# K and the attention output transposed by DMAs, weight pieces held apart from them, and early x transposed in two banks

## The diff under test

K is turned by four DMAs per block (one feature tile of 512 tokens each) from KF into new buffers KT, and the output of chunks 0 to 27 by one DMA per chunk straight into YB, where VectorE multiplies it by the gate in place; `ktr` goes, and `ytr` stays for the last four chunks. In the SyncE queue the order per chunk becomes: load of x, store of y, turn of K, turn of y, turn of x. GpSimd asks for a weight piece only after a named transposing DMA has landed, and SyncE waits for that piece before it turns K. Chunks 4 and 5 of x are loaded ahead of the end of the gate weights' load and turned inside the gate groups of block 0; early turned x goes through bank 3 and a second bank in alternation. Cut to its core:

```diff
+    KT = [sb(f"KT{i}", 4 * FH, BF16, pj_region(2 * i, 2 * i + 2)) for i in range(2)]
+    KTL = sb("KTL", 4 * FH, BF16, pj_region(14, 16))
...
+    def xtbank(c):
+        return bank[3 if c % 2 == 0 else {1: 6, 3: 6, 5: 7, 7: 4}[c]].bitcast(BF16)
+    def ktok(s):
+        return KTL if s == NS - 1 else KT[s % 2]
+    def yturned(c):
+        return c < NCH - 4
+    EARLY = list(range(16)) + [18, 19]
+    ASKED = [0]
+    for k in range(4 * (NS - 1)):
+        ASKED.append(min(ASKED[-1] + ((1, 2, 1, 2)[k % 4] if k >= 4 * (NS - 2)
+                                      else (1, 0, 1, 0)[k % 4]), len(EARLY)))
+    def piece_sem(n):
+        return (d_fc + d_pj)[n]
 # TensorE
-        def ktr(c):
-            kf = tok(KF[c // 4 % 2], c, 4)
-            for k in range(4):
-                m = e.transpose(TB[:, k * P:(k + 1) * P], kf[:, k, :], identb)
-            m.then_inc(p_kt, 1)
...
             qkg(0, "g", i)
-        xt(4)
-        e.wait_ge(v_xr, 5)
-        xt(5)
+            if i == 1:
+                xt(4)
+            if i == 2:
+                e.wait_ge(v_kf, 3)
+                xt(5)
         e.wait_ge(v_xr, 6)
         for j in range(4):
             bank_free(gnum(1, "q", j))
             qkg(1, "q", j, 0, 2 * CH)
-        xt(6)
-        e.wait_ge(v_xr, 7)
+            if j == 2:
+                xt(6)
+        e.wait_ge(a_th, 2)
         xt(7)
...
-                if ca:
-                    e.wait_ge(v_yb, ca)
-                ktr(ca)
...
                 e.wait_ge(v_yn, ca + 1)
+                e.wait_ge(v_k2, ca + 1)
                 state(ca)
-                e.wait_ge(v_k2, ca + 1)
-                ytr(ca)
+                if not yturned(ca):
+                    e.wait_ge(v_yb, ca)
+                    ytr(ca)
 # VectorE
         def k2(c):
-            e.tensor_tensor(out=tiles(K2[c % 2], H, DKH), in0=tiles(TB, H, DKH),
+            s, lo = c // 4, c % 4 * FH
+            if c % 4 == 0:
+                for i in range(4):
+                    e.wait_ge(d_kt[i], 16 * (s + 1))
+            if c >= 2:
+                e.wait_ge(p_st, c - 1)
+            e.tensor_tensor(out=tiles(K2[c % 2], H, DKH), in0=tiles(ktok(s)[:, lo:lo + FH], H, DKH),
...
-                k2(ca)
                 att(ca)
...
+                if ca and yturned(ca - 1):
+                    ybm(ca - 1)
+                k2(ca)
...
-                ybm(ca)
+                if not yturned(ca):
+                    ybm(ca)
 # GpSimd
-                if npiece < min(16, (ca + 1) * 2 // 3):
-                    fload(npiece)
-                    npiece += 1
                 qgm(ca + 1)
+                if ASKED[ca] < ASKED[ca + 1]:
+                    if 8 < cn <= NCH:
+                        e.wait_ge(d_xt[(cn - 1) % 2], 16 * ((cn - 9) // 2 + 1))
+                    elif ca:
+                        e.wait_ge(d_yt[(ca - 1) % 2], 16 * ((ca - 1) // 2 + 1))
+                for n in EARLY[ASKED[ca]:ASKED[ca + 1]]:
+                    fload(n)
 # SyncE
+        def kturn(s, i):
+            e.wait_ge(v_kf, 4 * s + i + 1)
+            if s >= 2 and i == 0:
+                e.wait_ge(v_k2, 4 * (s - 1))
+            e.dma_start_transpose(
+                out=ktok(s)[:].rearrange("p (c x) -> p c x", x=FH)[:, :, i * P:(i + 1) * P],
+                in_=KF[s % 2][:, i * SW:(i + 1) * SW]).then_inc(d_kt[i], 16)
+        def yturn(c):
+            e.wait_ge(v_yn, c + 1)
+            if c >= 2:
+                e.wait_ge(d_ys[c % 2], 16 * (c // 2))
+            e.dma_start_transpose(out=tiles(YB[c % 2], 4), in_=YN[c % 2][:]
+                                  ).then_inc(d_yt[c % 2], 16)
...
-        e.wait_ge(d_wt["wg"][0], 16)
-        for c in range(4, 8):
+        e.wait_ge(d_wt["wv"][1], 16)
+        for c in range(4, 6):
             xload(c)
+        e.wait_ge(d_xb[1], 32)
+        for c in range(6, 8):
+            xload(c)
+        e.wait_ge(d_xb[3], 32)
+        for i in range(4):
+            kturn(0, i)
...
-                if c - 3 < NCH:
-                    xturn(c - 3)
-                if i == 0 and 1 < s < NS:
+                ca = 4 * (s - 1) + i
+                if i == 1 and 1 < s < NS:
                     xstore(s)
-                ystore(4 * (s - 1) + i)
+                if ca and yturned(ca - 1):
+                    ystore(ca - 1)
+                if s < NS:
+                    if ASKED[ca] < ASKED[ca + 1]:
+                        e.wait_ge(piece_sem(EARLY[ASKED[ca + 1] - 1]), 16)
+                    kturn(s, i)
+                    yturn(ca)
+                    if c - 3 < NCH:
+                        xturn(c - 3)
+                else:
+                    ystore(ca)
```

More of the change, by code:

```diff
@@ L153, in build_program @@
     d_xt = [sem(f"d_xt{i}") for i in range(2)]
+    d_kt = [sem(f"d_kt{i}") for i in range(4)]
+    d_yt = [sem(f"d_yt{i}") for i in range(2)]
     d_xl, d_yl = sem("d_xl"), sem("d_yl")
@@ L156, in build_program @@
     d_out = [sem(f"d_out{i}") for i in range(3)]
-    p_xt, p_kt, p_sc, p_ca, p_g, p_o, p_st, p_yt, p_lg = [
-        sem("p_" + n) for n in ("xt", "kt", "sc", "ca", "g", "o", "st", "yt", "lg")]
+    p_xt, p_sc, p_ca, p_g, p_o, p_st, p_yt, p_lg = [
+        sem("p_" + n) for n in ("xt", "sc", "ca", "g", "o", "st", "yt", "lg")]
     v_bn, v_xr, v_k2, v_at, v_qf, v_kf, v_dn, v_rc, v_yn, v_sb, v_yb, v_su, v_nl = [
@@ L245, in xt @@
         def xt(c):
+            tb = xtbank(c)
             e.wait_ge(*xn_ready(c))
             for k in range(8):
-                m = e.transpose(TB[:, k * P:(k + 1) * P], XN[c % 2][:, k * P:(k + 1) * P],
+                m = e.transpose(tb[:, k * P:(k + 1) * P], XN[c % 2][:, k * P:(k + 1) * P],
                                 identb)
@@ L400, in pe_program @@
         xt(0)
-        e.wait_ge(v_xr, 1)
         xt(1)
@@ L411, in pe_program @@
             if i == 2:
-                e.wait_ge(v_xr, 3)
                 xt(3)
@@ L628, in act_program @@
         xnorm0(7)
-        phi(1, "q", 0)
-        phi(1, "q", 1)
+        for i in range(4):
+            phi(1, "q", i)
         if NX0 > 8:
             xnorm0(8)
-        phi(1, "q", 2)
-        phi(1, "q", 3)
         for s in range(1, NS):
@@ L676, in xrcopy @@
         def xrcopy(c):
-            e.tensor_copy(out=tok(XR[c // 4], c, 8), in_=tiles(TB, 8)
+            e.tensor_copy(out=tok(XR[c // 4], c, 8), in_=tiles(xtbank(c), 8)
                           )._wait_ge(p_xt, c + 1).then_inc(v_xr, 1)
@@ L690, in k2 @@
         def k2(c):
-            e.tensor_tensor(out=tiles(K2[c % 2], H, DKH), in0=tiles(TB, H, DKH),
+            s, lo = c // 4, c % 4 * FH
[5 more added lines that the diff above has]
+            e.tensor_tensor(out=tiles(K2[c % 2], H, DKH), in0=tiles(ktok(s)[:, lo:lo + FH], H, DKH),
                             in1=KGC[:].unsqueeze(2).to_broadcast([P, H, DKH]), op=ALU.mult
-                            )._wait_ge(p_kt, c + 1).then_inc(v_k2, 1)
+                            ).then_inc(v_k2, 1)
         def att(c):
@@ L700, in norm @@
             dn, rc = DN[c % 2][:], RC[c % 2][:]
+            if c >= 2 and yturned(c - 2):
+                e.wait_ge(d_yt[c % 2], 16 * (c // 2))
             e.tensor_scalar_add(out=dn.rearrange("p (r w) -> p r w", r=2).unsqueeze(3),
@@ L724, in ybm @@
         def ybm(c):
-            if c >= 2:
+            if yturned(c):
+                yt = tiles(YB[c % 2], 4)
+                e.wait_ge(d_yt[c % 2], 16 * (c // 2 + 1))
+            else:
+                yt = tiles(TB, 4)
+                e.wait_ge(p_yt, c - NCH + 5)
                 e.wait_ge(d_ys[c % 2], 16 * (c // 2))
@@ L729, in ybm @@
             e.scalar_tensor_tensor(out=tiles(YB[c % 2], 4), in0=tok(TH[c // 4 % 2], c, 4),
-                                   scalar=1.0, in1=tiles(TB, 4), op0=ALU.add, op1=ALU.mult
-                                   )._wait_ge(p_yt, c + 1).then_inc(v_yb, 1)
+                                   scalar=1.0, in1=yt, op0=ALU.add, op1=ALU.mult
+                                   ).then_inc(v_yb, 1)
         def hmul(f):
@@ L806, in dve_program @@
                 phi(0, kind, i)
+        for c in range(4, 6):
+            bn(c)
         e.wait_ge(a_tb, 21)
@@ L810, in dve_program @@
                         ).then_inc(v_su, 1)
-        for c in range(4, 8):
-            bn(c)
-        for c in range(4, 8):
-            xrcopy(c)
+        xrcopy(4)
+        xrcopy(5)
+        bn(6)
+        bn(7)
+        xrcopy(6)
+        xrcopy(7)
         if NX0 > 8:
@@ L953, in pool_program @@
         qgm(0)
-        npiece = 0
         for s in range(1, NS):
@@ L966, in pool_program @@
                     xnorm(cn)
-        for n in range(npiece, 20):
+        sdm(NCH - 4)
+        e.wait_ge(d_yt[(NCH - 5) % 2], 16 * ((NCH - 5) // 2 + 1))
+        for n in EARLY[ASKED[-1]:]:
             fload(n)
-        sdm(NCH - 4)
+        for j in range(2):
+            fload(16 + j)
         e.wait_ge(p_g, NG)
@@ L979, in pool_program @@
         qgm(NCH - 2)
-        for j in range(6, 9):
+        for j in (6, 8):
```

(1 more changed line is left out.)

## The computation

```python
xn = layernorm(x)                                # x: (8, 4096, 1024), float32
q, k = elu(xn @ W_Q.T) + 1, elu(xn @ W_K.T) + 1  # 8 heads of 64
v = xn @ W_V.T
# per token, per head, g = sigmoid(decay_log):
#   S = g*S + outer(k, v);  z = g*z + k
#   out = (q @ S) / (sum(z*q) + 1e-6)
y = out * sigmoid(xn @ W_g_w.T + W_g_b)
s = y @ W_O.T
h = relu(xn @ W_fc.T) ** 2                       # 1024 -> 4096
m = h @ W_proj.T                                 # 4096 -> 1024
# mem = 0.9*mem + m - reset, five steps; spikes / 5 depends on m by five thresholds
out = x + s * silu(spikes(m) / 5)
```

## Baseline

| what | before |
|---|---|
| measured, 3 runs | median 1263.1 us (1260.88 to 1391.58) |
| the profiled execution's own time | 1261.35 us |
| its span, slowest core (all cores) | 1259.8 us (1247.3 to 1259.8 us) |
| granted TensorE clock, slowest core | 0.993 |
| TensorE (PE) busy | 1223.6 us, 97% |
| VectorE / ScalarE / GpSimd busy | 54% / 30% / 17% |
| TensorE busy, 48 to 64 us | 11.86 of 16 us |
| TensorE busy, 80 to 100 us | 14.01 of 20 us |
| TensorE busy, 100 to 200 us | 100.00 of 100 us |
| the longest wait of TensorE after 60 us | 5.99 us before 99.23 us, for a turned x |
| one chunk's turn, `ktr` at 102.23 to `ktr` at 110.64 us | 8.41 us |
| DMA engines' busy share, 100 to 200 us in steps of 20 | 0.80, 0.76, 0.85, 0.61, 1.25 |

### One profiled run, no edit

The page is one execution under the profiler, slowest core; times in us unless marked ns, Lnnn a source line. Parts: engine busy times, 40 slices in busy tenths (PEclk is TensorE's granted clock), DMA queues, the critical chain, the costliest instruction groups (busy, mean ns, idle before and its releaser), DMA issues.

```text
span 1259.8 us, 18189 instructions; the slowest of 8 cores (1247.3 to 1259.8 us)
## 1 busy us (share of the span) xinstructions
PE 1223.6 (97%) x6690; PEld 584.5 (46%) x6690; DVE 685.3 (54%) x1085; ACT 378.0 (30%) x640; POOL 218.3 (17%) x295
## 2 busy tenths in 40 slices
PE   5888998999999999999999999999999999999997
PEld 4544554555544444444444444444444444444444
DVE  4465665666736544653465355536544654564366
ACT  4656665654220131023103301320131023003200
POOL 3244454533201100110010011001100110010011
PEclk9999999999999999999999999999999999999999
DMA  9788879763971201210221012012201220121011
GB/s 172 200 133 203 179 181 140 177 154 63 182 174 60 75 17 50 69 57 11 68 67 51 23 61 84 18 34 67 67 17 51 67 67 1 68 67 50 1 50 59
DMA packets 66376, 105.12 MB, mean 83 GB/s; under 512 B 29681, under 2 KB 38258, under 8 KB 64242
## 3 DMA queue, kind: packets, MB, share of 16 engines
q1 hardware_dynamic: 59808, 81.94, 22.8%
q0 software_dynamic: 6336, 22.02, 11.5%
q10 hardware_dynamic: 146, 0.00, 0.0%
HBM read 90.31 MB, written 29.36 MB: 95 GB/s over the span
## 4 chain that ended last, share of the span: by engine, by line
PE 91%; DMA 4%; DVE 2%; ACT 1%; issue 1%; POOL 1%; SPq 0%; DVEq 0%; ACTq 0%; POOLq 0%
PE pb L345 35%; PE pb L364 35%; PE pb L262 10%; PE pb L393 4%; PE pb L275 3%; DMA wg_sb<-wg 1%; DMA XRA<-XN 1%; DMA XB<-x_tok 1%; DMA XRB<-XN 1%; PE pb L290 1%; PE pb L311 1%; PE pb L322 1%; DVE bn L670 1%; PE pb L329 1%; PE pb L282 0%
## 5 line engine op out<-in xcount | busy, mean ns | idle before, releaser
L364 PE MATMUL pb<-pj_sb,HF 128*128 128x512 bf16 x2016 | 445.1, 379 | 0.0
L345 PE MATMUL pb<-XRF,fc_sb 128*128 128x512 bf16 x1792 | 387.9, 379 | 0.0
L364 PEld LDWEIGHTS pb<-pj_sb,HF 128*128 128x128 bf16 x2016 | 197.3, 98 | 237.9
L740 DVE TENSOR_TENSOR HF<-RL,pb 128x512 bf16<-128x512 bf16 x256 | 175.8, 687 | 232.4 <-ACT RL L581 232.4
L345 PEld LDWEIGHTS pb<-XRF,fc_sb 128*128 128x128 bf16 x1792 | 175.3, 98 | 211.4
L581 ACT ACTIVATE RL<-pb 128x512 bf16<-128x512 f32 x256 | 153.1, 598 | 322.5 <-PE pb L345 315.3
L997 POOL TENSOR_TENSOR OT<-OT,XO 128x512 f32<-128x512 f32 x63 | 79.7, 1265 | 802.2 <-DVE OT L770 802.2
L755 DVE SCALAR_TENSOR_TENSOR AC<-pb,AC 128x512 bf16<-128x512 f32 x252 | 173.9, 690 | 7.6
L586 ACT ACTIVATE TG<-AC 128x512 bf16<-128x512 bf16 x63 | 39.6, 629 | 427.1 <-DVE AC L755 427.1
L751 DVE TENSOR_SCALAR AC<-pb 128x512 bf16<-128x512 f32 x63 | 43.5, 691 | 156.0 <-PE pb L364 156.0
L393 PE MATMUL pb<-wo_sb,YBF 128*128 128x512 bf16 x256 | 65.5, 379 | 0.0
(11 more groups left out here) (95 smaller groups left out, 846.5 us busy)
## 6 DMA issues: line engine op xcount, KB each, us to landing
XB<-x_tok SPq DMA_DIRECT2D x32, 512.0 KB, 7.1
XO<-x_tok SPq DMA_DIRECT2D x64, 256.0 KB, 3.2
out<-OT SPq DMA_DIRECT2D x63, 256.0 KB, 2.2
fc_sb<-fc POOLq DMA_DIRECT2D x16, 512.0 KB, 7.7
pj_sb<-pj POOLq DMA_DIRECT2D x16, 512.0 KB, 15.7
XRF<-xr_s SPq DMA_DIRECT2D x7, 1024.0 KB, 4.8
xr_s<-XRB SPq DMA_DIRECT2D x4, 1024.0 KB, 8.6
xr_s<-XRA SPq DMA_DIRECT2D x4, 1024.0 KB, 7.5
```

Of the source, the lines that this page charges most:

```text
L345: m = e.matmul(fbank(f), fc[:, (ft * 8 + dk) * P:(ft * 8 + dk + 1) * P], xr[:, dk * SW:(dk + 1) * SW], start=dk == 0, stop=dk == 7)
L364: m = e.matmul(bank[3 + n % 3], HF[:, ft * SW + t * CH:ft * SW + (t + 1) * CH], pj[:, ft * D + d * FH:ft * D + (d + 1) * FH], start=ft == ...
L740: e.tensor_tensor(out=HF[:, ft * SW:(ft + 1) * SW], in0=RL[f % 2][:], in1=fbank(f), op=ALU.mult)._wait_ge(a_rf, f + 1).then_inc(v_h, 1)
```

## On the chip

New time over old: 1.0455, so slower.

The changed kernel takes 1318.8 us (median; lowest 1313.99) against 1261.99 us before: ratio 1.0455, 95% interval 1.0421 to 1.0489. The highest time of several kernels here belongs to executions in which one die ran at a lower clock; the ratios leave those out. The profiled execution took 1317.42 us.

A forecast was written before the change was run, and what follows sets the result against it. The prediction took TensorE to set the pace: 16.4 us of removed transposes and some 3 us at the start gave about 19 us, or 1244 us; 5 us of new waits made it 1249 us, range 1237 to 1290 us.

The forecast's parts named there:

- some of these overlap, and the buffers leave about a chunk of slack: Attention part: transfers partly overlap and buffers absorb delay, so only a few microseconds of new waits, 5 us against the gain.
- The sum of the loop without overlap: Attention part, two chunks: 7.6 + 2 x 4.3 + 4 x 2.2 = 25 us of DMAs, against TensorE's 16.8 us.
- half of the excess showed: Rival: DMA chain sets attention's pace; half of 8 us uncovered in 14 pairs costs 56 us, about 1300 us; slower chance 0.18.
- K's transposes: TensorE, per chunk: four transposes of K leave, saving 0.32 us in each of 32 chunks, 10.2 us.
- the output's term: TensorE, per chunk: four transposes of the output leave, saving 0.22 us in each of 28 chunks, 6.2 us.
- turning the x of chunks 4 and 5 inside the gate groups: Start of the kernel: removes TensorE's 2.11 and 0.98 us waits for copies out of the single bank, some 3 us.

## Review

### Why the prediction was wrong

The forecast was 1249 us, a gain of 14 us; the kernel takes 1318.8 us, 4.55% more than before.

**The main cause.** The attention part's pace is no longer set by TensorE but by a loop of DMAs: turn of x, weight piece, turns of K and the output, turn of x, next piece. GpSimd asks for a piece only after a turn has landed, and SyncE turns nothing until the piece has landed, so no piece overlaps with a turn. The loop takes 20.8 us per two chunks, against 15.9 us of TensorE's own work. The state update waits for it through VectorE, whose queue has the multiply of the previous output ahead of the scaling of K and the normalisation. Of the 56.1 us by which the profiled span grew, 42.6 lie in the 24 chunks of blocks 2 to 7. Another 6.8 lie in the FFN's first layer, where TensorE stood 5.04 us for a turn of the output behind one more weight piece (8.69 us). With no weight piece among the 24 chunks, and so without the two waits, they took 195.96 us instead of 250.72; before the change they took 208.09. So the pieces, with the waits that they bring, cost 54.8 us there, and the turns by themselves would have won 12.1. The two waits are the larger part of it: without both, the kernel took 1282.55 us, so some 36 of the 57 us came back.

**The failed step: "some of these overlap, and the buffers leave about a chunk of slack", with 5 us set against the gain.** The sum of the loop without overlap was in the forecast, 25 us against 16.8 for two chunks, and even its cost: it put the kernel at about 1300 us if half of the excess showed, but gave that a chance of 0.18. The diff itself answers it. Two waits, each for a completed transfer, leave no overlap between piece and turns. Only turns overlap with turns: one of the output went out at 183.90 us and took 2.38 us, and one of x followed at 185.17. So the loop took 20.8 us, with parts near those of the forecast (x 3.1 us instead of 4.3, piece 7.1 instead of 7.6, output 2.4 and K 2.5 instead of 2.2). That is 4.9 us more than TensorE needs, in each of twelve pairs of chunks, 59 us in all; 24 chunks took 250.72 us where 24 undisturbed ones take 190.8. Slack of a chunk takes up a delay once and can't take up one that comes back with every pair. Nor is it VectorE's order, by which the multiply of one chunk's output delays the next chunk's state: moving that multiply behind the normalisation won nothing (1321.57 us), and half of the waiting reappeared at the turned x, 2.0 to 5.2 us at the starts of five blocks.

**Would the waits only have to go?** That alone is not enough. Without SyncE's wait the kernel takes 1294.18 us, without GpSimd's as well 1282.55 us (ratio 1.0176), so the two waits cost about 36 of the 57 us, but the rest stays lost. Over all eight cores of the profiled executions the median for the 24 chunks was 205.1 us before and 247.3 after, 225.5 without SyncE's wait, 212.9 without both waits, and 196.0 with no piece. So of the 51 us that the pieces cost there, 34 are the two waits, and 17 are what the pieces and turns cost each other without them. Beside the pieces a turn of the output or of K takes 4 to 5 us in the median instead of 2.4, and at worst 21.12 us, which held the slowest core's TensorE for 16.81 us in one place; another core stood 12.57 us there, the other six at most 5.78 us anywhere in the 24 chunks. The trace of the kernel before already has such a turn, the one of x that TensorE waited for before 99.23 us:

```profile
87.85 11.14 DMA XRB<-XN
```

One rival is untested. The change also moved the pieces: the kernel before asked for two in three chunks, one at a time, and had asked for all 16 of the first weight by 266.79 us, while the changed kernel leaves six to the last four of the 24 chunks, where both 16.81 and 8.72 us were lost. No run took the waits out and kept the old order of the pieces, so the share of this stays open.

Why a turn is stretched beside pieces is open as well. The software queue's packets, which carry the weights, hold 3.5 KB on average (22.02 MB in 6336), while the change added 32,640 packets under 512 B. The Trainium skill, page "DMA: Bandwidth & Descriptors", section "Queues, rings and completion order", says that a DMA engine goes round its queues packet by packet. If the profile counts packets as that page does, small packets would then get the smaller share of bytes beside large ones. The stretched turns agree with that, but no run here varied the packet size.

**Which turn matters.** With the output's transposes back on TensorE, and both waits kept, the 24 chunks took 211.84 us, near the 208.09 of before; with K's back instead they took 237.18 us. It is the turn of the output, needed within a chunk, that ties TensorE to the loop. K's turn, needed a block later, held no state update in these chunks; 14.0 us of shorter waits stayed, for a turned x and for ScalarE's copies of V, and no run says what they came from. In the last block, where the pieces were asked for without waiting, one turn of K took 17.33 us and TensorE stood 20.79 us. That kernel's total, 1293.59 us, contains this wait.

**The gain from TensorE.** Forecast were 0.32 us per chunk for K's transposes and 0.22 for the output's, together 0.54. Undisturbed chunks went from 8.41 to 7.95 us, 0.46 less. With either kind put back on TensorE a chunk took 8.18 us, so each saves 0.23: the output's term was right and K's too large. The forecast took K's from the start of its group to the next start, but the q group ahead of it also changed: it holds TensorE 1.82 us up to the next start (200.02 to 201.84) instead of 1.73 (108.91 to 110.64).

**The start.** The forecast was 3 us for turning the x of chunks 4 and 5 inside the gate groups, since two waits for copies of the turned x (2.11 and 0.98 us) would go. They went, but TensorE stood 1.54 and 0.51 us for the normalised x in their place. The second half of block 1's q began at 58.19 us instead of 58.99, and at 56.40 to 59.79 us in the five other kernels with the same early part: on average about 1 us is won, not 3. The first matmul of block 2 nevertheless came 6.6 us later than before, and 14 us later in the median of the eight cores (106.7 against 92.5 us), as the slowest core of the kernel before is one of two that came late to it. The first turn of x by DMA waits for a store of turned x, and that store now stands behind four turns of K in SyncE's queue; it went out at 57.05 us instead of 52.01, and the turn at 66.67 instead of 63.77. The turns of the output follow later still: TensorE stood 9.39 us in the third chunk, for one that stood behind a weight piece of 8.98 us, and 7.00 us even with no piece in the way.

### What to carry to other kernels

Before work is moved off the bounding engine onto a queue, write down the loop that the queue then runs (each wait for a completed transfer, each transfer in the order of its queue) and compare its length with the time of one turn of the bounding engine; where the diff holds two kinds of transfer apart by waits, count no overlap between them. Ask of each moved transfer how soon its result is needed: K, needed a block later, held no state update in the 24 chunks; the output, needed within a chunk, tied TensorE to the loop. And follow a late result through the in-order queue of the engine that consumes it, since what stands behind it there is late too.

### What the runs showed of the hardware that was not expected

- A transposing DMA of 128x512 bf16 lands in 2.3 to 3.4 us in the median where it is held apart from the weight pieces or there are none, in 4.1 to 5.0 us where pieces of 512 KB run beside it without waits, and at worst in 17.33 and 21.12 us. Eight transfers of 512 KB had been asked for in the 11 us before the first of these; the second went out 6.5 us after two pieces were asked for.
- Held apart, a weight piece (7.1 against 7.6 us) and a turn of x (3.1 against 4.3 us) each gain little beside what the holding costs: 80.7 us of SyncE's queue.
- A wait of TensorE costs more than its length: after 4.28 us of idle time eight matmuls took 3.43 us instead of 1.89, at a granted clock of 0.53, close to the lower of its two levels (1.2 instead of 2.4 GHz), and the granted clock was 0.74 in the stretch from 80 to 100 us, which has the 9.39 us wait. In the 24 chunks the waits themselves sum to 41 us; 24 undisturbed chunks are 190.8 us, and the remaining 19 us of the 250.72 lie beside the waits, such slow groups among them.
